# Two DMA transposes for each head's probabilities, high part and low part, in place of one

## The chip, the cores and the metric

The kernel runs on one core of a Trainium2 chip. The metric is the device time of one execution in microseconds. Time before: 413.08 us, the median of 3 runs (411.06 to 413.69).

## The reference, cut to what matters

A layer with causal attention (16 heads, 4 batches of 512 tokens of width 128, heads of width 64), then a mixture of 8 experts, each followed by an addition and a layer norm.

```python
    q = jnp.einsum('qdh,bcd->bhcq', Q, x) * sq
    k = jnp.einsum('qdh,bcd->bhcq', K, x) * sq
    v = jnp.einsum('vdh,bcd->bhcv', V, x) * sv
    att = jnp.einsum('bhcq,bhCq->bhcC', q, k) / d_query
    att = jnp.where(causal, att, -jnp.inf)
    p = jax.nn.softmax(att, axis=-1)
    y = jnp.einsum('bhcC,bhCv->bhcv', p, v)
    z = jnp.einsum('dvh,bhcv->bcd', W, y) * (math.sqrt(d_embed / d_value) / num_heads)
    x = _layernorm(x + z)
    # then: gates (top 2 of 8), h = relu(x @ W1), out = sum over experts of gate * (h @ W2)
    x = _layernorm(x + ffn(x))
```

## The kernel before, in words

The kernel works in split precision: a float32 value is held as a high and a low part, and a product is made of three passes (high x high, high x low, low x high). The probabilities are split into two float16 parts.

The attention is a loop of 32 slots; slot s handles pair s, two heads (h = 0, 1) of one batch. Each engine has its own program, and they meet through semaphores only. In the slot of pair n:

- TensorE makes the scores of both heads (`scores`, L1152), in three pieces: q tiles 0 and 1, q tile 2, q tile 3. Under the causal mask q tile q needs q + 1 blocks of 128 x 128, so a head has 10 blocks, COLS = 1280 columns.
- VectorE finds the row maxima (L890, L895), ScalarE takes the exponentials into `p` (L688).
- ScalarE writes the high part of q tiles 0 and 1 of both heads into `ph` (`high_01`, L698, semaphore hi_01), and that of q tile 2 (`high_2`, L703, hi_2).
- GpSimd writes the high part of q tile 3, one head at a time (L508, hi_3), and the low parts: q tiles 0 and 1 of both heads (L499, lo_01), q tiles 2 and 3 a head at a time (L512, lo_23).
- SP turns one head at a time: the DMA transpose of L382 reads the 20 blocks of `ph` (high and low part, contiguous in a partition) and writes them to `p_t`.
- TensorE multiplies the turned blocks with the values (`values`, L1180: three products for each block, L1197 to L1199), two slots later.

`ph` and `p_t` have two places for pairs, so pair n uses what pair n-2 used. ScalarE's `high_01(n)` therefore waits for both transposes of pair n-2 (semaphores pt_in, L695), GpSimd's L508 for the one of its head, and SP's transpose of pair n waits until TensorE has used `p_t` of pair n-2 (pv_filled, L381).

SP's queue is one list. Between the two transposes of a slot it has, in slots 11 and 19, the load of a later batch of x (`x_nat`, L431), which waits for the sum `res` of an earlier batch (L840). After the second transpose of some slots come weight loads (L402), and around the last transposes the rows of gates (`c_row`, L412). ScalarE's list goes, from slot 3 on: exponentials of piece 0, `high_01`, the high part of the turned values (yt_hi, L677), exponentials of piece 1, and so on; VectorE makes yt_lo (L874) from yt_hi, and with it frees TensorE's bank for what comes next.

Of the kernel before, what the change touches and what calls it, by code (L numbers as in the profile page):

```python
# [14 lines left out]
P = 128  # L15
# [7 lines left out]
def post_ln_layer(nc, x, Q, K, V, W, Wg, W1, W2, out):  # L23
# [16 lines left out]
    COLS = 10 * P  # L40
# [94 lines left out]
    turn = 0  # L135
# [32 lines left out]
    with ExitStack() as ctx:  # L168
# [34 lines left out]
        p_t = at("p_t", [P, 2, 2, 2 * COLS], F16, place[2])  # L203
# [17 lines left out]
        p = sb("p", [P, 2, 2, COLS], F32)  # L221
        ph = sb("ph", [P, 2, 2, 2, COLS], F16)
# [88 lines left out]
        hi_01, hi_2, hi_3, lo_01, lo_23 = (sem("hi_01"), sem("hi_2"), sem("hi_3"), sem("lo_01"), sem("lo_23"))  # L311
# [52 lines left out]
        with nc.Block() as block:  # L364

            @block.sync
            def _(sp):
                sp.dma_start(x_nat[:, 0, :, :], x_tiles[0]).then_inc(in_x[0], 16)
                sp.dma_start(k_raw[:, :], K.rearrange("q d h -> q (d h)")).then_inc(in_k, 16)
                sp.wait_ge(in_q, 16)  # L370
                sp.dma_start(v_raw[:, :], V.rearrange("v d h -> v (d h)")).then_inc(in_v, 16)
                sp.dma_start(wo_raw[:, :], W.rearrange("d v h -> d (v h)")).then_inc(in_w, 16)
                sp.dma_start(x_nat[:, 1, :, :], x_tiles[1]).then_inc(in_x[1], 16)
                sp.dma_start(wg[:, :], Wg).then_inc(in_wg, 16)

                def turn(n, h):
                    if n == 0:
                        sp.wait_ge(m_filled, filled_at(("K", 1)))
                    sp.wait_ge(lo_23, 2 * n + h + 1)
                    if n >= 2:  # L380
                        sp.wait_ge(pv_filled, 2 * n - 3 + h)  # L381
                    sp.dma_start_transpose(  # L382
                        p_t[:, n % 2, h, :].rearrange("k (m q) -> k m q", q=P),
                        ph[:, n % 2, h, :, :].rearrange("p a c -> p (a c)")).then_inc(pt_in[n % 2][h], 16)

                def load_w(k):
                    if k == 2:
                        sp.wait_ge(m_filled, filled_at(("k", 3 * HP - 1)))
                    elif k == 1:
                        sp.wait_ge(w_lo, 1)  # L390
                    elif k in (4, 5):
                        sp.wait_ge(w_lo, k - 1)
                    elif k == 6:
                        sp.wait_ge(m_filled, filled_at(("k", NP - 1)))
                    c = CHUNKS[k]
                    for i in range(2):
                        e = c % 4 * 2 + i
                        dst = raw_place(k)[:, i * F:(i + 1) * F]
                        src = W1[e]
                        if c >= 4:  # L400
                            dst, src = dst.rearrange("f (c d) -> f c d", d=D), w2_tiles[e]
                        sp.dma_start(dst, src).then_inc(raw_sem(k)[0], 16)  # L402

                def load_c(g):
                    b, e = g // E, g % E
                    if e == 0:
                        sp.wait_ge(c_out, 16 * (b + 1))
                    if g == 0:
                        sp.wait_ge(m_filled, filled_at(("v", UNITS * B - 1)))
                    elif g >= 4:  # L410
                        sp.wait_ge(scaled, g - 3)
                    sp.dma_start(c_row[:, g % 4, :],  # L412
                                 c_dram[b, e:e + 1].to_broadcast([P, T])).then_inc(c_in[g % 4], 16)

                def store(b):
                    sp.wait_ge(x_norm, QT * (B + b + 1))
                    sp.dma_start(out_tiles[b], x2[:, b % 2, :, :]).then_inc(out_stored, 16)

                def store_half(b, half):
                    sp.wait_ge(x_norm, QT * (B + b) + (half + 1) * QT // 2 - half)  # L420
                    if half == 1:
                        sp.wait_ge(last_norm, 1)
                    tiles = half_tiles(half)
                    sp.dma_start(out_tiles[b][:, tiles, :], x2[:, b % 2, tiles, :]).then_inc(out_stored, 16)

                for s in range(1, NP):
                    turn(s - 1, 0)
                    if s in (HP + 3, 2 * HP + 3):
                        b = s // HP + 1
                        sp.wait_ge(m_low, low_at(("z", b - 2)))  # L430
                        sp.dma_start(x_nat[:, b % 2, :, :], x_tiles[b]).then_inc(in_x[b], 16)  # L431
                    turn(s - 1, 1)
                    if s + 1 in SPLIT_IN:
                        load_w(CHUNKS.index(SPLIT_IN[s + 1]))
                    if s == NP - 2:
                        load_w(5)
                        load_w(6)
                        load_w(7)
                turn(NP - 1, 0)
                load_c(0)  # L440
                load_c(1)
                turn(NP - 1, 1)
                load_c(2)
                load_c(3)
                for b in range(B):
                    for g in range(E * b + 4, E * b + 8):
                        load_c(g)
                    if b + 1 < B:
                        for g in range(E * b + 8, E * b + 12):
                            load_c(g)  # L450
                    if b >= 1 and b + 1 < B:
                        store(b - 1)
                store(B - 2)
                store_half(B - 1, 0)
                store_half(B - 1, 1)
                sp.wait_ge(out_stored, 16 * (B + 1))

            @block.gpsimd
            def _(pool):
# [42 lines left out]
                def low_23(n, h):  # L502
                    v = 2 * n + h
                    pool.wait_ge(exp_done, 8 * n + 7 + h)
                    if n >= 2:
                        pool.wait_ge(pt_in[n % 2][h], 16 * (n // 2))
                    last = slice(Q_AT[3], COLS)
                    pool.tensor_copy(ph[:, n % 2, h, 0, last], p[:, n % 2, h, last]).then_inc(hi_3, 1)  # L508
                    pool.wait_ge(hi_2, n + 1)
                    pool.wait_ge(hi_3, v + 1)  # L510
                    cols = slice(Q_AT[2], COLS)
                    pool.tensor_tensor(ph[:, n % 2, h, 1, cols], p[:, n % 2, h, cols], ph[:, n % 2, h, 0, cols],  # L512
                                       ALU.subtract).then_inc(lo_23, 1)
# [134 lines left out]
            def _(act):  # L648
# [43 lines left out]
                def high_01(n):  # L692
                    if n >= 2:
                        for h in range(2):
                            act.wait_ge(pt_in[n % 2][h], 16 * (n // 2))  # L695
                    act.wait_ge(exp_done, 8 * n + 4)
                    cols = slice(0, Q_AT[2])
                    nc.scalar.activation(ph[:, n % 2, :, 0, cols], p[:, n % 2, :, cols], ACT.Copy).then_inc(hi_01, 1)  # L698
# [387 lines left out]
            def _(pe):  # L1086
# [93 lines left out]
                def values(n, h):  # L1180
                    b, head = n // HP, n % HP * 2 + h
                    v = 2 * n + h
                    pe.wait_ge(pt_in[n % 2][h], 16 * (n // 2 + 1))
                    pe.wait_ge(m_low, low_at(("v", UNITS * b + QT * (head // 8 + 1) - 1)))
                    pe.wait_ge(ones_done, min(b, 1) + 1)
                    if v == 0:
                        pe.wait_ge(m_low, low_at(("V", 1)))
                    else:
                        pe.wait_ge(y_done, v)
                    if h == 1 and n + 2 in BOUND_IN:  # L1190
                        pe.wait_ge(m_low, low_at(("b", BOUND_IN[n + 2])))
                    for q in range(QT):
                        o, o1 = ps_y[:, q * VW:q * VW + DV], ps_y[:, q * VW:(q + 1) * VW]
                        for j in range(q + 1):
                            hi, lo = [p_t[:, n % 2, h, pt_block(a, q, j) * P:(pt_block(a, q, j) + 1) * P]
                                      for a in range(2)]
                            nc.tensor.matmul(o1, hi, v1[b % 2][:, j, head, :], start=j == 0, stop=False)  # L1197
                            nc.tensor.matmul(o, hi, v2[b % 2][:, j, head, :], start=False, stop=False)  # L1198
                            ins = nc.tensor.matmul(o1, lo, v1[b % 2][:, j, head, :], start=False, stop=j == q)  # L1199
                    ins.then_inc(pv_filled, 1)  # L1200
# [194 lines left out]
```

## Time and profile before

| | us |
|---|---|
| median of 3 runs | 413.08 (411.06 to 413.69) |
| the profiled execution | 410.8 |
| its span, first to last instruction | 409.0 |
| TensorE busy | 390.1 (95%) |
| VectorE busy | 327.7 (80%) |
| GpSimd busy | 305.8 (75%) |
| ScalarE busy | 290.9 (71%) |
| DMA queue of SP and its packets, share of the 16 engines | 71.3% |

The granted clock of TensorE is at full speed in all slices but the last one. The attention fills the span from 13 us to about 296 us, the experts the rest. Busy times count each instruction with its modelled end, so a busy TensorE is not one at its peak.

### The profile page before, as it was taken

Reading aid. Unit: us, or ns where it says so; the run is one execution under the profiler, and the core shown is the slowest. Engines: PE = TensorE matmul, PEld = TensorE weight load, DVE = VectorE, ACT = ScalarE, POOL = GpSimd, SP = SyncE. Lnnn points to the kernel's source line nnn. Section 1 sums busy time; section 2 is a strip of 40 time slices with the busy share of each in tenths; the row PEclk is TensorE's granted clock in tenths of the full one; section 3 lists DMA queues with packets and bytes.
Section 4 is the critical chain, followed back from the end, with each engine's and each line's share of the span. In section 5 each row is a group of like instructions: output and inputs, shape, how many; then the busy total and the mean of one; then the engine's idle time right before and its main releaser. Section 6 shows DMA issues by size and latency. Waiting matters only on the chain.

```text
span 409.0 us, 11545 instructions
## 1 busy us (share of the span) xinstructions
PE 390.1 (95%) x4318; PEld 301.3 (74%) x4318; DVE 327.7 (80%) x751; ACT 290.9 (71%) x557; POOL 305.8 (75%) x298
## 2 busy tenths in 40 slices
PE   7899999999999999999799999999989999999992
PEld 6666677777777777777577777777778788888881
DVE  2698798888789898888788877888848768788774
ACT  2598878888888888887788888888763454444440
POOL 2278768787777879987589997889997527778593
PEclk9999999999999999999999999999999999999997
DMA  7229866798997999989698888799998122232430
GB/s 177 81 40 183 167 132 130 138 173 160 165 168 130 156 164 149 190 149 169 143 157 165 163 155 167 155 169 180 197 181 205 53 96 90 78 119 89 117 90 26
DMA packets 178710, 57.43 MB, mean 140 GB/s; under 512 B 167040, under 2 KB 174208, under 8 KB 178464
## 3 DMA queue, kind: packets, MB, share of 16 engines
q1 hardware_dynamic: 178512, 56.12, 71.3%
q10 hardware_dynamic: 144, 0.59, 0.6%
q8 instruction: 35, 0.57, 0.6%
q14 instruction: 19, 0.16, 0.1%
HBM read 13.64 MB, written 1.11 MB: 36 GB/s over the span
## 4 chain that ended last, share of the span: by engine, by line
PE 44%; POOL 20%; DMA 11%; ACT 9%; issue 8%; DVE 7%; SPq 1%; POOLq 0%; DVEq 0%; ACTq 0%
PE ps_s L361 15%; PE ps_m L361 11%; POOL ph L512 11%; DMA p_t<-ph 10%; PE ps_s L1167 5%; ACT p L688 4%; POOL ph L508 3%; DVE top_raw L890 3%; POOL ph L499 3%; PE ps_z L361 2%; PE ps_y L1197 2%; DMA q_raw<-in_L_attn_Q_dram 1%; PE ps_y L1199 1%; PE ps_y L1198 1%; ACT yt_hi L677 1%
## 5 line engine op out<-in xcount | busy, mean ns | idle before, releaser
L512 POOL TENSOR_TENSOR ph<-p,ph 128x896 f16<-128x896 f32 x64 | 121.5, 1899 | 22.6 <-ACT ph L703 17.4
L688 ACT ACTIVATE p<-ps_s,top 128x128 f32<-128x128 f32 (+3 forms) x256 | 117.6, 532 | 21.2 <-DVE top L895 20.7
L890 DVE TENSOR_REDUCE top_raw<-ps_s 128x2 f32<-128x256 f32 (+3 forms) x128 | 102.0, 818 | 22.5 <-PE ps_s L1175 22.3
L1167 PE MATMUL ps_s<-kt,qt 64*128 64x128 f32 (+3 forms) x768 | 86.9, 344 | 1.6 <-DVE kt L874 0.7
L1167 PEld LDWEIGHTS ps_s<-kt,qt 64*128 64x128 f32 x768 | 54.8, 185 | 28.6 <-issue 12.4
L792 ACT ACTIVATE qt<-ps_s 128x512 fp32r<-128x512 f32 x64 | 38.3, 599 | 52.1 <-PE ps_s L361 52.0
L1197 PEld LDWEIGHTS ps_y<-v,p_t 128*128 128x128 f16 x640 | 57.3, 97 | 10.4 <-issue 7.5
L1197 PE MATMUL ps_y<-v,p_t 128*128 128x66 f16 x640 | 64.7, 195 | 0.0
L1198 PE MATMUL ps_y<-v,p_t 128*128 128x64 f16 x640 | 64.1, 192 | 0.0
L1199 PE MATMUL ps_y<-v,p_t 128*128 128x66 f16 x640 | 64.0, 193 | 0.0
L1023 DVE SCALAR_TENSOR_TENSOR kt<-ps_s,qt 128x512 fp32r<-128x512 f32 x64 | 44.0, 687 | 18.2 <-ACT qt L792 16.6
L1198 PEld LDWEIGHTS ps_y<-v,p_t 128*128 128x128 f16 x640 | 58.1, 98 | 0.1
L1199 PEld LDWEIGHTS ps_y<-v,p_t 128*128 128x128 f16 x640 | 58.1, 97 | 0.0
L499 POOL TENSOR_TENSOR ph<-p,ph 128x768 f16<-128x768 f32 x32 | 53.0, 1655 | 6.1 <-ACT ph L698 5.9
L361 PE MATMUL ps_s<-xh,w 128*128 128x512 f32 x192 | 54.7, 394 | 0.0
L508 POOL CAST ph<-p 128x512 f16<-128x512 f32 x64 | 39.1, 612 | 17.6 <-ACT p L688 17.1
L559 POOL TENSOR_TENSOR acc<-acc,part_out 128x512 f32<-128x512 f32 x26 | 33.7, 1295 | 21.7 <-DVE part_out L960 21.6
L361 PEld LDWEIGHTS ps_s<-xh,w 128*128 128x128 f32 x192 | 35.8, 188 | 8.4 <-POOL xh L522 0.2
L698 ACT ACTIVATE ph<-p 128x768 f16<-128x768 f32 x32 | 27.0, 845 | 10.3 <-DMA p_t<-ph 8.1
L907 DVE SCALAR_TENSOR_TENSOR y<-ps_y,v_size,r_sum 128x256 f32<-128x256 f32 x64 | 31.0, 484 | 2.3
L361 PE MATMUL ps_m<-xt,wq 128*128 128x512 f32 x96 | 31.1, 432 | 0.1
L361 PE MATMUL ps_m<-xt,wk 128*128 128x512 f32 x96 | 30.1, 421 | 0.2 <-DVE v L854 0.2
(179 smaller groups left out, 760.0 us busy)
## 6 DMA issues: line engine op xcount, KB each, us to landing
c_row<-c_rows SPq DMA_DIRECT2D x32, 256.0 KB, 3.3
x_nat<-in_L_attn_x_dram SPq DMA_DIRECT2D x4, 256.0 KB, 4.3
p_t<-ph SPq DMA_TRANSPOSE x64, 5.3
w_raw<-in_L_ffn_W_dram SPq DMA_DIRECT2D x8, 128.0 KB, 2.9
out_dram<-x SPq DMA_DIRECT2D x3, 256.0 KB, 2.4
q_raw<-in_L_attn_Q_dram ACTq DMA_DIRECT2D x1, 512.0 KB, 6.1
k_raw<-in_L_attn_K_dram SPq DMA_DIRECT2D x1, 512.0 KB, 7.6
v_raw<-in_L_attn_V_dram SPq DMA_DIRECT2D x1, 512.0 KB, 5.4
```

Source lines behind the costliest of these rows:

```text
L361: last = nc.tensor.matmul(dst, w_parts[a], m_parts[b], start=start and k == 0, stop=stop and k == 2)
L499: pool.tensor_tensor(ph[:, n % 2, :, 1, cols], p[:, n % 2, :, cols], ph[:, n % 2, :, 0, cols], ALU.subtract).then_inc(lo_01, 1)
L508: pool.tensor_copy(ph[:, n % 2, h, 0, last], p[:, n % 2, h, last]).then_inc(hi_3, 1)
L512: pool.tensor_tensor(ph[:, n % 2, h, 1, cols], p[:, n % 2, h, cols], ph[:, n % 2, h, 0, cols], ALU.subtract).then_inc(lo_23, 1)
L688: nc.scalar.activation(p[:, n % 2, h, Q_AT[q]:Q_AT[q] + w], ps_s[:, (3 * n + k) % 2, h, S_AT[q]:S_AT[q] + w], ACT.Exp, bias=top[:, n % 2, ...
L792: nc.scalar.activation(hid_hi[i % HID_RING], up_bank[i % UP_RING], ACT.Relu).then_inc(hid_hi_done, 1)
L890: nc.vector.tensor_reduce(top_raw[:, n % 2, q, :, 0], ps_s[:, (3 * n + k) % 2, :, S_AT[q]:S_AT[q] + w], AX.X, ALU.max, negate=True).then_i ...
L1023: nc.vector.scalar_tensor_tensor(out=hid_lo[i % HID_RING], in0=up_bank[i % UP_RING], scalar=0.0, in1=hid_hi[i % HID_RING], op0=ALU.max, op ...
L1167: nc.tensor.matmul(banks[h][:, S_AT[q]:S_AT[q] + w], qt[rows[h], n % 2, a, q * P:w], kt[rows[h], n % 2, c, 0:w], start=i == 0 and q == PIE ...
L1197: nc.tensor.matmul(o1, hi, v1[b % 2][:, j, head, :], start=j == 0, stop=False)
L1198: nc.tensor.matmul(o, hi, v2[b % 2][:, j, head, :], start=False, stop=False)
L1199: ins = nc.tensor.matmul(o1, lo, v1[b % 2][:, j, head, :], start=False, stop=j == q)
```

## The change

The transpose of a head is issued as two, one for the high part and one for the low part, each of 10 blocks. The one for the high part waits for hi_01, hi_2 and hi_3, the one for the low part for lo_23, as the single transpose did before. Both count on the same semaphore, so whoever waits for a head waits for 32 in place of 16.

```diff
-                def turn(n, h):
+                def turn_part(n, h, part):
                     if n == 0:
                         sp.wait_ge(m_filled, filled_at(("K", 1)))
-                    sp.wait_ge(lo_23, 2 * n + h + 1)
+                    if part == 0:
+                        sp.wait_ge(hi_01, n + 1)
+                        sp.wait_ge(hi_2, n + 1)
+                        sp.wait_ge(hi_3, 2 * n + h + 1)
+                    else:
+                        sp.wait_ge(lo_23, 2 * n + h + 1)
                     if n >= 2:
                         sp.wait_ge(pv_filled, 2 * n - 3 + h)
                     sp.dma_start_transpose(
-                        p_t[:, n % 2, h, :].rearrange("k (m q) -> k m q", q=P),
-                        ph[:, n % 2, h, :, :].rearrange("p a c -> p (a c)")).then_inc(pt_in[n % 2][h], 16)
+                        p_t[:, n % 2, h, part * COLS:(part + 1) * COLS].rearrange("k (m q) -> k m q", q=P),
+                        ph[:, n % 2, h, part, :]).then_inc(pt_in[n % 2][h], 16)
+
+                def turn(n, h):
+                    turn_part(n, h, 0)
+                    turn_part(n, h, 1)
```

```diff
@@ low_23 (GpSimd)
-                        pool.wait_ge(pt_in[n % 2][h], 16 * (n // 2))
+                        pool.wait_ge(pt_in[n % 2][h], 32 * (n // 2))
@@ high_01 (ScalarE)
-                            act.wait_ge(pt_in[n % 2][h], 16 * (n // 2))
+                            act.wait_ge(pt_in[n % 2][h], 32 * (n // 2))
@@ values (TensorE)
-                    pe.wait_ge(pt_in[n % 2][h], 16 * (n // 2 + 1))
+                    pe.wait_ge(pt_in[n % 2][h], 32 * (n // 2 + 1))
```

## Rows read from the trace of the kernel before

**Rows 1.** The page: busy time, and the span in 40 slices
```profile
PE 390.1 (95%) x4318; PEld 301.3 (74%) x4318; DVE 327.7 (80%) x751; ACT 290.9 (71%) x557; POOL 305.8 (75%) x298
...
PE   7899999999999999999799999999989999999992
...
DMA  7229866798997999989698888799998122232430
```

**Rows 2.** Stretches: slots 3, 6, 7, 9, 11, 12, 20, 24 to 27; then 304 to 308
```profile
core 0: us, PE busy (x) PEld busy (x) DVE busy (x) ACT busy (x) POOL busy (x), PEclk, DMA share, GB/s
40.02:49.87 9.85, 8.99 (x121) 6.85 (x120) 8.82 (x20) 8.80 (x18) 7.39 (x7) 1.00 0.90 170
67.94:76.81 8.87, 8.62 (x119) 6.46 (x118) 6.94 (x15) 6.91 (x15) 6.46 (x5) 1.00 0.88 167
76.81:85.26 8.45, 8.45 (x116) 6.38 (x117) 7.52 (x17) 7.55 (x16) 6.71 (x6) 1.00 0.75 142
102.17:110.62 8.45, 8.45 (x117) 6.39 (x117) 7.27 (x16) 7.29 (x15) 6.57 (x6) 1.00 0.85 154
110.62:119.51 8.89, 8.89 (x122) 6.83 (x122) 7.73 (x17) 7.64 (x16) 6.51 (x6) 1.00 0.94 160
119.51:128.61 9.10, 9.01 (x122) 6.84 (x122) 8.00 (x17) 8.54 (x17) 6.48 (x5) 1.00 1.07 171
188.85:200.13 11.28, 9.02 (x122) 6.88 (x122) 8.19 (x18) 8.82 (x18) 6.59 (x5) 1.00 1.17 187
226.05:234.61 8.56, 8.53 (x117) 6.39 (x117) 7.18 (x16) 7.18 (x16) 7.82 (x8) 1.00 0.83 156
234.61:243.27 8.66, 8.53 (x116) 6.39 (x116) 7.18 (x16) 7.18 (x16) 8.19 (x8) 1.00 0.83 144
243.27:252.39 9.12, 8.72 (x117) 6.46 (x117) 7.19 (x16) 7.20 (x16) 7.04 (x6) 1.00 0.95 188
252.39:261.83 9.44, 9.12 (x120) 6.87 (x120) 7.88 (x17) 8.07 (x18) 7.82 (x6) 1.00 0.82 156
...
304.00:308.00 4.00, 4.00 (x50) 3.56 (x49) 0.00 (x0) 1.20 (x3) 3.89 (x6) 1.00 0.96 184
```

**Rows 3.** Who waited for whom: us in total, times, longest
```profile
ACT ph L698 <- DMA p_t<-ph: 8.1, 10, 2.3
...
DVE acc L960 <- DMA c_row<-c_rows: 4.0, 1, 4.0
...
PEld ps_y L1197 <- DMA p_t<-ph: 0.8, 3, 0.3
```

**Rows 4.** The chain of waits, 165 to 200 us: start, us, what
```profile
169.59 6.23 DMA p_t<-ph
...
175.89 0.04 ACT ph L698
...
184.22 0.04 ACT ph L698
...
186.19 0.69 DVE res L840
186.90 0.38 SPq L431
...
187.38 7.61 DMA p_t<-ph
...
195.82 0.59 ACT yt_hi L677
196.43 0.70 DVE yt_lo L874
...
197.18 0.65 PE ps_m L1137 x4
```

**Rows 5.** The same chain near 241 us, and ScalarE's timeline there
```profile
240.57 0.88 SPq L382
...
241.55 6.74 DMA p_t<-ph
...
248.36 0.84 ACT L698 ACTIVATE ph<-p 128x768 f16<-128x768 f32 x1 [1.17 <-DMA p_t<-ph]
```

**Rows 6.** SP's transposes: of all (ns, min/median/max), then its timeline at three places
```profile
L382 SPq DMA_TRANSPOSE p_t<-ph x64: 2942/3132/4810, 27.5 to 304.6; - x64
...
105.26 6.67 SPq L382 DMA_TRANSPOSE p_t<-ph  x2
...
255.77 6.07 SPq L382 DMA_TRANSPOSE p_t<-ph  x2
...
255.77 3.02 SPq L382 DMA_TRANSPOSE p_t<-ph  x1
```

**Rows 7.** GB/s in 40 slices: 255 to 263 us, then 188 to 200 us
```profile
GB/s 0 0 0 0 0 0 0 0 0 20 198 219 215 207 212 220 220 212 220 220 215 219 218 198 148 164 234 214 207 209 221 211 219 224 212 212 227 216 209 198
...
GB/s 125 60 225 324 282 236 89 0 0 2 9 9 60 288 288 291 292 290 298 257 140 12 99 289 292 290 288 282 196 0 47 219 211 212 217 218 218 218 218 197
```

**Rows 8.** The timeline of GpSimd, ScalarE and TensorE's weight loads, 102 to 106 us
```profile
103.34 1.89 POOL L512 TENSOR_TENSOR ph<-p,ph 128x896 f16<-128x896 f32 x1 [0.72 <-ACT ph L703]
...
105.93 1.91 POOL L512 TENSOR_TENSOR ph<-p,ph 128x896 f16<-128x896 f32 x1
...
102.42 0.84 ACT L703 ACTIVATE ph<-p 128x768 f16<-128x768 f32 x1
...
104.04 0.10 PEld L1197 LDWEIGHTS ps_y<-v,p_t 128*128 128x128 f16 x1 [0.27 <-issue]
```

## The prediction

> **What bounds the kernel now.** I read the page's busy shares first: TensorE is busy 95% of the span and the 16 DMA engines carry the transposes nearly without a pause until slice 30 of 40 [rows 1]. Slices 3 to 29 are the attention: 32 slots, one for each pair of heads. So two things could set the pace there, and the stretch view decides between them. I cut it at the first score product (L1167) of a slot. A slot without extra work takes 8.45 us, and TensorE is busy for 8.45 of them, while the DMA share is 0.75 to 0.85 [rows 2]. In such a slot the transposes cost nothing: TensorE is the bound, and nothing that starts them earlier can shorten it.
>
> Some slots are longer than others with the same work. That is where this change can earn something, so I price them by pairs [rows 2]. Slot 6 takes 8.87 against 8.45: 0.42. Slots 24 and 25: 8.56 and 8.66 against 8.45: 0.11 and 0.21. Slot 26, with the same 117 matmuls as slot 9: 9.12 - 8.45 = 0.67. Slot 27 against slot 11 (both have a z bank to turn): 9.44 - 8.89 = 0.55. Slot 20 against slot 12: 11.28 - 9.10 = 2.18. Slot 3 has no twin; there TensorE is idle for 9.85 - 8.99 = 0.86. Sum 5.0 us.
>
> The table of waits names the cause: ScalarE, ahead of the high parts of q tiles 0 and 1 (L698), waited 10 times for a transpose, 8.1 us in total and 2.3 at most [rows 3]. That instruction overwrites the half of ph that head 1 of pair n-2 is being transposed from, so it waits for that landing. TensorE itself waited for p_t only 3 times, 0.8 us. The chain of waits shows the worst case from end to end: x_nat is issued at 186.90 after a wait for `res`, the transpose behind it takes 7.61 us to ScalarE's ph, then yt_hi, yt_lo, and TensorE's L1137 [rows 4]. A milder one: low part done at 240.57, the issue 0.88 later, 6.74 us in flight, ScalarE idle for 1.17 [rows 5].
>
> **What is removed and added.** 64 transposes of 20 blocks become 128 of 10. The bytes are the same. VectorE, ScalarE, GpSimd and TensorE run the same instructions; only the counts they wait for double. On SP's queue each slot has four issues in place of two.
>
> **The price of a half issue.** No row shows a transpose of 10 blocks. A whole one holds SP for 2.94 to 4.81 us, median 3.13 [rows 6]. If the time goes by blocks a half is 1.57; if it doesn't depend on size it is 3.13. The DMA view tells which end is near. Two in a row hold SP from 255.77 for 6.07 us, the first for 3.02 [rows 6]. Their packets flow at 198 to 234 GB/s for the whole time, with one dip to 148 and 164 in two slices of 0.2 us where one ends and the next begins [rows 7]: about 0.1 us is lost there. Behind x_nat, where the queue has work piled up, the same packets flow at 282 to 298 [rows 7]. So the lower rate is not what the DMA engines can do: it is the pace at which SP hands blocks over, 0.15 us each, and a new instruction costs 0.1 on top. A fixed share as large as a whole ordinary issue, 0.38 us (x_nat, [rows 4]), would give (3.13 - 0.38) / 2 + 0.38 = 1.76. I take 1.6, near the nearly unbroken flow, with 0.1 from one issue to the next; 3.13 stays as the far end.
>
> **What moves.** Take pair 9. The high part of head 0 is whole when ScalarE's L703 ends, 102.42 + 0.84 = 103.26 [rows 8]; the low parts (L512) end at 103.34 + 1.89 = 105.23 and 105.93 + 1.91 = 107.84 [rows 8]. Before, two issues fill 105.26 to 111.93 [rows 6]. After, with 1.6: high 0 at 103.3 to 104.9, low 0 at 105.26 to 106.86, high 1 at 106.96 to 108.56, low 1 at 108.66 to 110.26. Head 1 is handed over 1.7 us earlier, and lands so much earlier (same tail). With 1.76 it is 1.2, with 2.0 0.3, with 2.1 nothing. SP then needs 4 x 1.7 = 6.8 us of a slot of 8.45, against 6.7 before.
>
> The added waits (hi_01, hi_2, hi_3) stand ahead of high 0. Behind them on SP are low 0, head 1, x_nat (L431), the weight loads (L402) and c_row (L412). None gets later, since high 0 is complete before low 0 in every slot. The older wait, for the product that frees p_t, now has to be over 2 us earlier: pair 10's place is free after values(8, 0), which start at 104.04 [rows 8], and its high part is ready no sooner than 111.7. It costs nothing; with that cover of 6 us gone, high 0 would go out with low 0 as before. c_row goes out some 1.6 us earlier at the end of the attention, and VectorE waits 4.0 for it there [rows 3]; but TensorE is busy 4.00 of 4.00 us in that stretch [rows 2], so it is worth nothing.
>
> **The sum.** Nine of the ten waits of L698 are 1.2 us or less, so 1.7 us of earlier landing takes all of them away: 0.42 + 0.11 + 0.21 + 0.67 + 0.55 + 0.86 = 2.8 us. The tenth, 2.3 us in slot 20, stays for the most part: x_nat goes out between the two heads, after `res`, and head 1 comes behind it now as before. But `res` itself hangs on ScalarE's previous late start (the chain goes from the transpose issued at 169.59 over L698 to res, [rows 4]), so some 0.5 of it goes too. From that I take off 0.3, since slot 3's idle time has other causes beside it. Sum 3.0 us, from a span of 409.0 and an execution of 410.8. That execution lies 2.3 under the median of the three runs, 413.08; what is missing to the median is at least as likely to be more such waits, so I take 3.0 from the median: 410.0.
>
> **A rule that speaks against it.** The dip of 0.1 us between two transposes in [rows 7] is all that a second one costs where rows show it. The Trainium skill ("DMA: Bandwidth & Descriptors", Rules for kernel authors and the measured table of Bandwidth) says to coalesce and to use one transfer instead of two that share the engines; its 0.95 us at 64 KB and 6.15 at 1 MB give, as an estimate, a fixed 0.6 us a transfer. By it the DMA engines would work 1.2 us more in a slot, and it would be rival 2 below. That table is of HBM loads; no run here shows it for transposes.
>
> **Rivals.** 1. *More comes back.* If every late landing goes, slot 20's included, it is 5.0 us: 408.1, 1.2% faster. For it: the chain in [rows 4] passes through two transposes, and the runs over 413 may hold more such waits than the profiled one. Against it: x_nat's place. 2. *Nothing comes back.* The DMA engines, not SP, set when the last half lands: their share is 0.85 in a plain slot and 1.17 in slot 20 [rows 2]. If each extra transfer costs them 0.6 us, it is 0.85 x 8.45 + 1.2 = 8.4 of 8.45, head 1 lands when it did, and the time is 413. The flow of 290 GB/s speaks against it. The same result comes if the late landings (6.7 to 7.6 us in place of 5) just move on with the new order. 3. *SP becomes the bound.* If a half costs over 2.0 us (8.45 / 4, less the gap), the slot follows SP. At 2.4 it is 4 x 2.5 = 10.0, 1.55 more in 30 slots: 46 us, 459. At 3.13 it is 12.9, 4.5 more: 134 us, near 547. Only a large fixed share makes it so, and the pace in [rows 7] speaks against one. A half of 2.1 would give 8.8 and 10 us, 423. 4. *The high half isn't earlier*: that would need SP to be busy until low 0; it is free from about 102, so I give it no chance of its own.
>
> **How the numbers follow.** Forecast 0.48 (408.5 to 412), rival 1 0.20, rival 2 0.17 (412 to 415), rival 3 0.15. About 1% (4.1 us) is what a measurement of this kernel can tell from no change. Faster by more: rival 1 and the edge of the forecast, 0.22. Slower by more: rival 3 and a little of rival 2, 0.16. Within: 0.62. The range 406.5 to 416 leaves out nearly all of rival 3 and a tail of rival 1, 0.18 in all; it holds half prices of up to 2.0.
>
> **What would show it.** Issues of p_t: 128, median 1.5 to 1.8 us; over 2.0 is rival 3, and then SP's queue has no idle time and slots are of equal, longer length. The L698 row of the waits: from 8.1 us in 10 to 2 or less in 1 or 2. Plain slots still 8.45; slots 24 to 27 like their twins; slot 20 still some 1.5 too long (gone: rival 1). If L698's waits go and the time doesn't, the waits weren't what made those slots long, and the sum falls.

## The result, and the profile after

| | before | after |
|---|---|---|
| median of the runs | 412.49 us (4 runs, 411.06 to 413.69) | 408.08 us (4 runs, 406.96 to 409.06) |
| ratio, 95% interval | | 0.9894 (0.9845 to 0.9943) |
| profiled execution | 410.8 us | 409.06 us |
| its span | 409.0 us | 407.2 us |

The change saves 4.4 us, 1.1%, and the interval of the ratio leaves out 1. The two profiled spans differ by only 1.8 us. In the profiled execution of the changed kernel TensorE waits 1.21 us for q_raw at 5.7 us (0.92 before), and then its granted clock is 0.50 (1.2 of 2.4 GHz) from 8 to 12 us, where that of before has 1.00; the first slot starts at 15.17 in place of 12.99. From there to the end it is 392.0 against 396.0 us, 4.0 less.

First the stretches, cut at the first score product of slots 3, 6, 7, 9, 11, 12, 20 and 24 to 27 as in [rows 2] (columns: from and to, length, busy time of PE, PEld, DVE, ACT, POOL, clock, DMA share, GB/s), with the stretch of the start last:

```profile
42.01:51.12 9.11, 9.00 (x121) 6.83 (x120) 8.83 (x20) 8.74 (x18) 7.33 (x7) 1.00 0.97 155
69.22:77.68 8.46, 8.46 (x117) 6.39 (x116) 7.26 (x16) 7.27 (x15) 6.56 (x6) 1.00 0.91 161
77.68:86.14 8.46, 8.46 (x117) 6.39 (x117) 7.26 (x16) 7.26 (x15) 6.56 (x6) 1.00 0.93 155
103.05:111.50 8.45, 8.45 (x117) 6.39 (x117) 7.28 (x16) 7.29 (x15) 6.56 (x6) 1.00 0.95 155
111.50:120.39 8.89, 8.89 (x122) 6.83 (x122) 7.72 (x17) 7.63 (x16) 6.51 (x6) 1.00 0.83 134
120.39:129.48 9.09, 9.00 (x122) 6.84 (x121) 7.98 (x17) 8.53 (x17) 6.46 (x5) 1.00 1.17 196
189.67:199.94 10.27, 9.00 (x121) 6.86 (x121) 7.98 (x17) 8.58 (x17) 6.50 (x5) 1.00 1.18 185
225.87:234.32 8.45, 8.45 (x117) 6.39 (x117) 7.28 (x16) 7.29 (x15) 7.98 (x8) 1.00 0.81 144
234.32:242.77 8.45, 8.45 (x117) 6.40 (x116) 7.27 (x16) 7.28 (x15) 8.11 (x8) 1.00 0.96 162
242.77:251.23 8.46, 8.46 (x118) 6.40 (x118) 7.28 (x16) 7.30 (x15) 7.09 (x7) 1.00 1.02 186
251.23:260.38 9.15, 8.95 (x122) 6.83 (x121) 7.62 (x16) 7.79 (x17) 7.66 (x6) 1.00 1.02 160
...
8.00:12.00 4.00, 4.00 (x16) 3.16 (x16) 0.98 (x2) 1.31 (x3) 0.00 (x0) 0.50 0.96 205
```

The plain slots (7, 9) are as long as before, 8.45 us, all of it TensorE. The long ones got shorter: slot 3 by 0.75, slot 6 by 0.41, slots 24 to 26 by 0.11, 0.21 and 0.66, slot 27 by 0.29, slot 20 by 1.01. Together 3.4 of the 4.0 us. Slots 6 and 24 to 26 are now as long as plain ones. What is left over is above all slot 20, 10.27 against slot 12's 9.09.

The table of waits shows why (who waited for whom: us in total, times, longest). L708 is the line that was L698:

```profile
ACT ph L708 <- DMA p_t<-ph: 1.3, 1, 1.3
```

The transposes' own line in the view of p_t (duration ns, min/median/max):

```profile
L388 SPq DMA_TRANSPOSE p_t<-ph x128: 1252/1410/2950, 27.6 to 303.5; - x128
```

Ten waits of 8.1 us [rows 3] are one of 1.3; TensorE's three for p_t are gone. The median issue is 1.41 us, against 3.13 of a whole one [rows 6]. The one wait that stays is in slot 20, and the chain of waits there (start, us, what) has the form of [rows 4]:

```profile
186.78 0.69 DVE res L850
187.49 0.37 SPq L441
...
188.03 1.33 SPq L388
...
189.45 5.35 DMA p_t<-ph
...
195.63 0.59 ACT yt_hi L687
```

x_nat (L441) goes out at 187.49, after res, and only then the two halves of head 1.

SP's timeline at the two halves of pair 8, head 0, together and each alone:

```profile
95.75 3.18 SPq L388 DMA_TRANSPOSE p_t<-ph  x2
...
95.75 1.33 SPq L388 DMA_TRANSPOSE p_t<-ph  x1
...
97.68 1.25 SPq L388 DMA_TRANSPOSE p_t<-ph  x1
```

And the flow from 94 to 102 us, GB/s in 40 slices:

```profile
GB/s 292 288 275 288 284 282 271 232 72 0 3 0 0 0 27 210 218 212 205 210 211 200 135 94 96 211 202 128 9 8 10 9 14 278 287 292 307 273 215 10
```

The first half's issue is over at 97.08. Its packets start in the slice at 96.8 and flow at 200 to 218 GB/s until 98.4, long after SP has let go of it. So that rate is not SP's pace.

### The profile page after: what moved, and what is told of

It is laid out like the page before. It is cut to its first block, busy times and chain, and to the rows that moved or that the text cites. A ratio compares the mean times of both kernels' runs of the same rounds, so it can differ in the third digit from the quotient of the medians.

```text
span 407.2 us, 11735 instructions
## 1 busy us (share of the span) xinstructions
PE 391.3 (96%) x4318; PEld 302.3 (74%) x4318; DVE 328.6 (81%) x751; ACT 291.7 (72%) x557; POOL 305.6 (75%) x298
## 3 DMA queue, kind: packets, MB, share of 16 engines
q1 hardware_dynamic: 180560, 56.12, 75.8%
## 4 chain that ended last, share of the span: by engine, by line
PE 78%; ACT 8%; DVE 5%; issue 4%; DMA 3%; POOL 1%; SPq 0%; DVEq 0%; ACTq 0%; POOLq 0%
PE ps_m L361 20%; PE ps_s L361 15%; PE ps_s L1177 15%; PE ps_z L361 5%; PE ps_y L1207 5%; PE ps_y L1209 4%; ACT p L698 4%; PE ps_y L1208 4%; PE ps_m L1217 3%; PE ps_s L1185 2%; DVE top_raw L900 2%; DMA q_raw<-in_L_attn_Q_dram 2%; DMA p_t<-ph 1%; DVE yt_lo L884 1%; ACT yt_hi L687 1%
## 5 line engine op out<-in xcount | busy, mean ns | idle before, releaser
L698 ACT ACTIVATE p<-ps_s,top 128x128 f32<-128x128 f32 (+3 forms) x256 | 117.6, 532 | 21.1 <-DVE top L905 20.4
L708 ACT ACTIVATE ph<-p 128x768 f16<-128x768 f32 x32 | 27.0, 845 | 4.5 <-DMA p_t<-ph 1.3
```

The lines of the kernel that those rows point to most:

```text
L698: nc.scalar.activation(p[:, n % 2, h, Q_AT[q]:Q_AT[q] + w], ps_s[:, (3 * n + k) % 2, h, S_AT[q]:S_AT[q] + w], ACT.Exp, bias=top[:, n % 2, ...
```

## The experiments

Two theories of the gain stood at first. *Waits*: all of it is ScalarE's wait ahead of L708, which the earlier landing removes. *Something else*: the scatter of executions, the cutting itself, or the DMA engines' way with smaller transfers. For each kernel I also took from its trace the time from the end of a head's low part (GpSimd) to the landing of its last transpose, head 1, median of pairs 3 to 29 ("late by"), and how long SP was in issues for a pair, mean of the same pairs; the short gaps between issues are not in it. The last column is the length of slot 20. Each kernel has line numbers of its own: the line of `high_01`, L708 in the changed kernel, is L703 in split late and L711 in the quarters. Each round of runs had the kernel before beside it, and the ratios are to that.

| kernel | median us | ratio to before (95%) | waits of the L708 line for p_t | late by | SP a pair | slot 20 |
|---|---|---|---|---|---|---|
| before | 411.43 to 412.49 | | 8.1 in 10 | 6.4 | 6.55 | 11.28 |
| changed | 408.08 | 0.9894 (0.9845 to 0.9943) | 1.3 in 1 | 4.8 | 6.1 | 10.27 |
| changed, again | 407.19 | 0.9905 (0.9874 to 0.9935) | 1.9 in 1 | 4.9 | 6.2 | 10.85 |
| split late | 411.04 | 0.9983 (0.9953 to 1.0012) | 7.8 in 10 | 6.5 | 6.3 | 10.55 |
| three places of ph, whole | 405.52 | 0.9857 (0.983 to 0.9883) | none | 6.2 | 6.5 | 9.10 |
| three places of ph, halves | 405.54 | 0.9837 (0.9808 to 0.9865) | none | 4.9 | 6.15 | 9.11 |
| counts of their own | 405.86 | 0.9878 (0.9847 to 0.9908) | 0.3 in 1 | 4.7 | 6.2 | 9.29 |
| x_nat last | 406.25 | 0.9864 (0.9831 to 0.9897) | none | 4.7 | 6.1 | 9.10 |
| both of these | 405.60 | 0.9837 (0.9808 to 0.9866) | none | 4.7 | 6.1 | 9.09 |
| whole, x_nat last | 409.27 | 0.9937 (0.9909 to 0.9965) | 3.8 in 6 | 6.1 | 6.4 | 9.43 |
| 15 and 5 blocks, late | 418.46 | 1.0143 (1.0097 to 1.0189) | 14.6 in 12 | 7.3 | 7.3 | 12.26 |
| three issues a head | 435.76 | 1.0595 (1.0542 to 1.0648) | 31.0 in 24 | 8.3 | 8.4 | 12.60 |
| quarters | 506.73 | 1.227 (1.2206 to 1.2333) | 84.9 in 29 | 13.1 | 10.7 | 14.04 |

**The changed kernel once more.**

> The changed kernel once more, beside the others, as their control. Theory (the gain is ScalarE's waits ahead of L708 that are gone): 3.5 to 5 us less than before, L708 waits for p_t at most twice, plain slots 8.45 us. Rival (the 4 us between the medians were mostly the scatter of executions): 0 to 2 us less.

4.2 us less than the kernel before beside it, inside the expected 3.5 to 5. The gain is no scatter.

**Split, but late.** One part of the change alone, the cut:

```diff
-                    if part == 0:
-                        sp.wait_ge(hi_01, n + 1)
-                        sp.wait_ge(hi_2, n + 1)
-                        sp.wait_ge(hi_3, 2 * n + h + 1)
-                    else:
-                        sp.wait_ge(lo_23, 2 * n + h + 1)
+                    sp.wait_ge(lo_23, 2 * n + h + 1)
```

> Both halves wait for the low part, so nothing goes out earlier than in the kernel before; only the cutting in two is left. Theory (the early issue brings the gain, and a half costs 1.3 to 1.5 us of SP): the last half of a pair is handed over at most 0.2 us earlier or later than the single transpose was, L708 waits 5 to 9 us in total again, and the time is within 1.5 us of before. Rival (the cutting itself helps, as two halves of 1.33 cost SP less than one whole of 3.0, or as shorter transfers are less held up by others): at least half of the gain of the changed kernel stays, 2 us or more, with L708 waiting under 3 us.

411.04 us, no gain that can be measured, and the wait is back (its table of waits):

```profile
ACT ph L703 <- DMA p_t<-ph: 7.8, 10, 1.6
```

The gain is the early issue of the high half. The cut alone neither helps nor costs: head 1 lands 6.5 us after its low part, against 6.4.

**Three places of ph.** The other way to the same end: the transposes stay whole and late, but ScalarE no longer has to wait for them. Two of the edited places; every other use of ph goes by thirds in the same way.

```diff
-        ph = sb("ph", [P, 2, 2, 2, COLS], F16)
+        ph = sb("ph", [P, 3, 2, 2, COLS], F16)
...
-                            act.wait_ge(pt_in[n % 2][h], 16 * (n // 2))
+                            act.wait_ge(pt_in[(n - 3) % 2][h], 16 * ((n - 3) // 2 + 1))
```

> The kernel before with whole transposes, but ph has three places for pairs in place of two (the room comes from laying the gate rows and two of the four x1 tiles over p, which is done with by then), so L708's counterpart waits for the transposes of pair n-3. No transpose goes out earlier. Theory (only the wait for the landing costs time): no wait of that line for p_t, slots 24 to 27 like their twins, slot 20 at 9.1 to 9.3 in place of 11.3, and 4.5 to 5.5 us less than before, somewhat more than the change itself brings. Rival (the earlier landing helps TensorE or the DMA engines in another way): 0 to 1.5 us less.

405.52 us, some 6 less than before, more than the change brings and more than the 4.5 to 5.5 expected. No wait of that line, slot 20 at 9.10. The landings are as late as ever (6.2 us), so lateness in itself costs nothing. This shows the theory from the other side. The same with the early halves:

> The changed kernel's early halves and three places of ph together. Theory (the wait is the only thing in the attention that the transposes cost): the same as three places with whole transposes, within 0.7 us; plain slots 8.45. Rival (an earlier landing is worth something of its own, as for TensorE's 3 waits of 0.8 us): 1 us or more below it.

405.54 against 405.52 (two rounds, each with its own kernel before): with the wait gone, an earlier landing is worth nothing. TensorE's three waits for p_t, 0.8 us, are in the trace with whole transposes and not in that with halves, so they cost nothing either. The six runs lie between 405.35 and 405.62, those of the kernel before beside it between 410.74 and 414.00. Part of the scatter of the kernel before went with these waits, but not all scatter is theirs. The runs of three places with whole transposes go up to 406.92, and those of two kernels below that have no such wait either up to 407.06 and 407.92. The trace at 407.06 ("both of these" in the table) has its first slot at 14.44 us and a granted clock of 0.67 from 8 to 12 us, where that of three places has 12.54 and 1.00: there it is the start, as in the first trace of the changed kernel.

**What is left in slot 20.** Two ways to take the last wait away. Counts of their own for the halves, so that ScalarE waits for the high ones alone:

```diff
-                            act.wait_ge(pt_in[n % 2][h], 32 * (n // 2))
+                            act.wait_ge(pt_in[n % 2][h][0], 16 * (n // 2))
```

GpSimd waits for `[1]`, the low halves, ahead of its own low parts (low_01 and the second half of low_23).

> The changed kernel, but high and low half count on semaphores of their own: ScalarE's L708 waits only for the high halves of both heads, GpSimd's low parts for the low halves. Theory: in slot 20 the high half lands 1.07 us before the low one in the trace of the changed kernel (193.74 against 194.81), so slot 20 gets some 1.0 us shorter and the time 0.5 to 1.3 us less than the changed kernel's; nothing else moves. Rival: GpSimd now meets a wait of its own for the low half ahead of its low parts, and the gain is given back: within 0.4 us of the changed kernel.

Slot 20 fell to 9.30 (stretches, first fence below), and the median is 1.3 us less than the changed kernel beside it, the upper end of the expected 0.5 to 1.3. The intervals of the two ratios overlap; it is the trace that shows the effect. Its table of waits has none of GpSimd for p_t, so the rival falls. Then x_nat behind head 1:

```diff
                     turn(s - 1, 0)
+                    turn(s - 1, 1)
                     if s in (HP + 3, 2 * HP + 3):
...
-                    turn(s - 1, 1)
```

> The changed kernel with x_nat's load in slots 11 and 19 issued after the transposes of head 1 in place of ahead of them. Theory (what is left of slot 20's excess, 1.2 to 1.8 us over slot 12, is the place of x_nat, which holds head 1 back until res is there and then flows ahead of it): no wait of L708 for p_t, slot 20 at 9.1 us, 1.2 to 1.8 us less than the changed kernel. Rival (head 1's landing there is late for another reason, as other packets that hold the queue up): slot 20 stays at 10.3 or more, no gain.

Slot 20 is 9.10 (second fence), as in the kernel with three places of ph, and so are all other slots from 3 on, within 0.02 us. The median is 406.25: 0.9 less than that of the changed kernel run again, 1.8 less than its first, where 1.2 to 1.8 was expected. Three of its six runs are at 406.9 and over, so the median hardly tells it from the other kernels near 405.6. Slots 20 of the two kernels, by stretch:

```profile
187.22:196.52 9.30, 9.01 (x122) 6.87 (x121) 8.00 (x17) 8.58 (x17) 6.46 (x5) 1.00 1.17 183
```

```profile
187.21:196.31 9.10, 9.01 (x121) 6.84 (x120) 8.00 (x17) 8.54 (x17) 6.47 (x5) 1.00 1.17 171
```

> Counts of their own for the halves and x_nat behind head 1, both in the changed kernel. Theory (both remove the same wait): no more than the better of the two alone, about 405.5 us, like the kernel with three places of ph. Rival (each removes something of its own): 1 us or more below that.

405.60: both together are no better than three places of ph, as they remove the same wait. Without more memory no version here is faster; it is 1.6 to 2.5 us below the changed kernel (407.19 and 408.08).

> The kernel before, whole transposes, with x_nat's load in slots 11 and 19 behind the transpose of head 1. Theory (slot 20's long wait is x_nat's place and the late landing together; the other waits are late landings alone): slot 20 near 9.1 to 9.4, slots 3, 6 and 24 to 27 as long as before, 1.8 to 2.5 us less than before. Rival (slot 20 is long since a whole transpose lands late there whatever stands before it): slot 20 over 10 us, under 1 us less.

409.27, 3.1 us less than before, more than the 1.8 to 2.5 expected. Slot 20 is at 9.43 as expected, but the waits elsewhere also fell, from ten to six (3.8 us); slots 3 and 26 are at 9.10 and 8.48 here, slot 6 stays at 8.89. One trace cannot tell whether the moved load or chance spared them.

**The price of an issue.** Each half cut in two once more:

```diff
+                    for c in range(2):
+                        at = slice(c * COLS // 2, (c + 1) * COLS // 2)
...
+                            ph[:, n % 2, h, part, at]).then_inc(pt_in[n % 2][h], 16)
```

> Each half cut in two once more: 256 transposes of 5 blocks, at the same moments. It measures the fixed price of an issue. Theory (SP's time goes by blocks, with 0.1 us from one to the next): 0.65 to 0.85 us each, SP at 6.5 to 7.5 us of 8.45, the time within 1.5 us of the changed kernel. Rival (a fixed share of 0.4 us or more in each): 1.1 us or more each, SP at 9 to 10 us a slot, slots of 9 us or more and 15 to 50 us slower.

506.73 us, 23% slower. The rival had the issue right (1.1 us or more), but neither expectation the time: 94 us more than before, where the rival had 15 to 50. An issue of 5 blocks holds SP nearly as long as one of 10 (the line in the view of p_t):

```profile
L390 SPq DMA_TRANSPOSE p_t<-ph x256: 1198/1277/3070, 26.9 to 403.5; - x128
```

ScalarE and TensorE now both wait for landings (table of waits):

```profile
ACT ph L711 <- DMA p_t<-ph: 84.9, 29, 6.3
...
PEld ps_y L1210 <- DMA p_t<-ph: 33.7, 28, 4.0
```

SP's row from 149.98 on has no break between issues:

```profile
149.98 15.42 SPq L390 DMA_TRANSPOSE p_t<-ph  x11
```

15.42 us for 11 of them, 1.4 each with the gaps. Eight make 11.2 us, and the 28 slots from slot 3 on take 11.8 us on average. TensorE's granted clock is lower too, 0.93 over the span, but TensorE is busy only 84% of it (96% in the changed kernel); that the clock adds nothing to the loss was not shown.

The DMA engines are not what holds the quarters up. In their flow from 150 to 158 us, GB/s in 40 slices, there are gaps between one issue's packets and the next one's:

```profile
GB/s 195 221 200 130 3 5 170 216 210 268 23 0 55 212 201 53 10 9 93 115 80 0 0 45 207 216 224 123 4 0 119 224 207 211 58 0 15 197 218 211
```

And the packets of SP's queue took 61.4% of 504.4 us, 310 us, as in the changed kernel (75.8% of 407.2, 309), for 128 transposes more. Three issues a head:

```diff
+                    for a, e in (((0, 7), (7, 10)) if part == 0 else ((0, 10),)):
```

> The changed kernel with only the high half cut once more, into 7 and 3 blocks: three issues a head, six a slot. In the trace of the quarters an issue of 5 blocks held SP for 1.2 to 1.3 us, as one of 10 does. Theory (an issue has a floor of about 1.25 us whatever its size, and the slot pays only where the floors add up to more than TensorE's 8.45 us): issues of 1.2 to 1.4 us, 6 x 1.35 = 8.1 us a slot, just under: slots without extra work stay at 8.45 to 8.6, and the time is 0 to 4 us over the changed kernel's, not 100. Rival (the quarters were slow since small transposes flow worse on the DMA engines, in proportion to their number): half of the quarters' loss for half of the added issues, 30 to 60 us more.

Its line in the view of p_t, then SP's timeline from 154.74:

```profile
L389 SPq DMA_TRANSPOSE p_t<-ph x192: 1220/1306/2945, 25.3 to 330.0; - x192
```

```profile
154.74 18.50 SPq L389 DMA_TRANSPOSE p_t<-ph  x12
```

The median issue is 1.31 as expected, but the time is 28 us over the changed kernel, not 0 to 4. The expectation multiplied the median and left out the issues that go over the floor and the gaps between issues. Here 12 take 18.50 us, so a pair holds SP for 9.25 us and not 8.1; the mean of pairs 3 to 29 is 9.0, of which 8.4 in issues and 0.6 in gaps. That is above TensorE's 8.45. The rival's 30 us are missed by little, so the time does not refute it. The packets do: SP's queue has 302 us of them (69.9% of 432.5), against 309 in the changed kernel, so smaller transposes do not flow worse in proportion to their number. At last 15 and 5 blocks, both late:

```diff
+                    a, e = ((0, 15), (15, 20))[part]
```

> Both transposes of a head wait for the low part as in the kernel split late, but they are of 15 and 5 blocks. It prices an issue by size: 5 and 10 blocks cost 1.2 to 1.3 us where SP had no other transpose under way, 20 blocks 2.95. Theory (a floor up to about 10 blocks, then 0.15 to 0.17 us for each further block, as fast as the blocks leave): 15 blocks hold SP for 2.0 to 2.3 us. Rival (in proportion to blocks, with the floor only for small ones at the end): 15 x 0.13 = 1.9 or less. The time is that of the kernel split late, within 1.5 us.

SP's timeline at one issue of 15 blocks:

```profile
115.98 1.56 SPq L384 DMA_TRANSPOSE p_t<-ph  x1
```

Where SP had been idle, an issue of 15 blocks takes 1.56 us. The theory's 2.0 to 2.3 falls; the rival's 1.9 or less holds as a bound, but the times are in proportion to nothing. So, after idle time, 5, 10, 15 and 20 blocks hold SP for 1.20, 1.33, 1.56 and 3.0 us: a floor, a small slope, and a step somewhere between 15 and 20; sizes between were not tried. The time missed its expectation as well, 418.46 in place of about 411. The landing goes with it: SP is in issues for 7.3 us a pair against 6.3, head 1 is late by 7.3 against 6.5, and the wait is 14.6 us.

Directly behind another issue the times are different. The same issue with the 5 blocks behind it:

```profile
115.98 3.52 SPq L384 DMA_TRANSPOSE p_t<-ph  x2
```

In the median of pairs 3 to 29, head 0, the 5 blocks take 1.84 us there, where behind 5 blocks (quarters) they take 1.28, and 10 blocks behind 10 (split late) take 1.49. So, with SP idle before and the gap counted, 20 blocks hold it for 3.5 us as 15 and 5, for 2.95 as 10 and 10, and for 3.1 as a whole (medians). What makes an issue wait for the one ahead of it is open.

**Waits and time together.** In all 13 traces I summed slots 3 to 30. The five kernels with none of the wait, or 0.3 us of it, take 242.5 to 242.7 us. The others follow the total of the wait:

| wait of `high_01`'s line for p_t, us | 1.3 | 1.9 | 3.8 | 7.8 | 8.1 | 14.6 | 31.0 | 84.9 |
|---|---|---|---|---|---|---|---|---|
| slots 3 to 30, us over 242.5 | 1.2 | 1.7 | 1.1 | 3.6 | 4.6 | 11.9 | 24.5 | 88.5 |
| SP a pair with the gaps, us | 6.4 | 6.5 | 6.5 | 6.6 | 6.6 | 7.5 | 9.0 | 11.4 |

From left to right: changed, changed again, whole with x_nat last, split late, before, 15 and 5 blocks, three issues, quarters. The loss begins well before SP's sum reaches the slot's 8.45 us: 15 and 5 blocks cost 7.4 us over split late with SP at 7.5. What a longer sum does at first is to make landings later, and what costs is ScalarE's wait for them. In the quarters SP's 11.4 us are nearly the mean slot, 11.8, and with three issues 9.0 of 9.5: there SP comes close to setting the pace, and the loss grows fast.

## Why the prediction was right, point by point

- **TensorE bounds the plain slots.** Right: 8.45 before and after. Right too that the gain lies in the long slots, by pairs of twins. Of the terms, slots 6, 24, 25 and 26 came back to within 0.01 (forecast 0.42, 0.11, 0.21, 0.67; measured 0.41, 0.11, 0.21, 0.66). Slot 3 gave 0.75 of 0.86; the 0.3 taken off for other causes was too much. Slot 27 gave 0.29 of 0.55: it stays at 9.13 to 9.15 in every kernel that has no such wait there, so slot 11 was not its twin; TensorE's weight loads wait 1.0 us for kt in slot 27 and 0.7 in slot 11. Slot 20 gave 1.01 where 0.5 was forecast, and 0.43 in the second trace.
- **The sum.** 3.0 forecast against 4.4 measured (4.2 the second time), inside the range but a third short. At 408.08 the time is just below the forecast's own bounds (408.5 to 412) and on rival 1's number, 408.1, while rival 1's condition, slot 20 gone as well, was not met: that the number fits it is luck. The profiled execution of before was one of its shorter ones; the text named it as likely that the median holds more of these waits, and did not price them. The traces bear out 3.4 us in the slots, so about 1 us of the 4.4 is accounted for by no trace. With no wait at all the time is 405.5, 6 to 7 below before, where rival 1 had 5.0.
- **The earlier landing.** 1.7 us forecast; the median lateness of head 1 fell from 6.4 to 4.8, 1.6. Split late shows it is the early issue alone.
- **What fails is the mechanism behind the half's price.** The step "it is the pace at which SP hands blocks over, 0.15 us each, and a new instruction costs 0.1 on top" is wrong, and that the price came out near it was luck. The value taken, 1.6, was near the measured median of 1.41 only because at 10 blocks the pace and the floor happen to give nearly the same time. An issue has a floor of 1.2 us; the flow of 200 to 234 GB/s that was read as SP's pace goes on after SP has finished. By that step a quarter would have cost 0.8 us and been harmless; it took 1.28, and the quarters cost 94 us.
- **Rival 3 (SP becomes the bound).** Its condition was put as 2.0 us an issue, and the fixed share that it needs was called unlikely. The share is there, 1.2 us. At two issues a head SP is in issues for 6.1 us of 8.45, so it did not decide; at three it holds SP for 9.0 with the gaps and did. But SP's sum against the slot is not where the loss begins: 15 and 5 blocks lose at 7.5.
- **Rival 2 (nothing comes back)** fell: L708's waits went from ten to one. The packets of SP's queue did take more time, 75.8% of 407.2 against 71.3% of 409.0 us, 17 us for 64 added transfers. But that is no price of a transfer: the quarters add 192 and have 18 us more, split late adds 64 and has 10 (73.9% of 408.6). The 0.6 us estimated from the Trainium skill's table ("DMA: Bandwidth & Descriptors", Bandwidth) would be 38 us for 64 and 115 for 192; the traces have far less, and none of it reached the plain slots.
- **Rival 1** holds in its mechanism: what it said would come back with x_nat's place does (slot 20 at 9.10), only not by this change.

## What to carry to other kernels

When a transfer lands late, ask first who waits for the landing: here it was not the reader of the result but the engine that wanted to overwrite the source. A third place for the source removed that wait altogether. The earlier issue removed most of it, and on top of it a separate count for the part that is overwritten first, or a load moved one place back in the queue, removed the rest. Before a transfer is cut in pieces, add up what its issues and the gaps between them hold the queue for: with a floor of 1.2 us each, two a head cost nothing, three 6% and four 23% against before. The sum need not reach the slot of the bounding engine to cost time, if someone waits for the landing. And a twin slot prices a stall only if its work is the same; a kernel with the wait removed is the better measure.

## What the runs showed of the hardware that was not expected

- When SP had been idle, its time for a DMA transpose depends little on size up to 15 blocks of 128 x 128 (1.20, 1.33 and 1.56 us for 5, 10 and 15), and is then 3.0 for 20. Two of 10 blocks with 0.6 us between them take 1.33 + 1.25 = 2.58 us; back to back it is 2.95 with the gap (split late), little less than one of 20. What holds SP in the last quarter of a whole one, and in 5 blocks behind 15, was not tried.
- The packets of a transpose flow at some 200 to 220 GB/s when it goes out alone and at 270 to 307 when work had piled up, in halves as in whole ones. SP's issue of a half is over before most packets have left (97.08 us, with packets until past 98.4), so SP does not set the lower rate; what does, no run here tells.
